# Seven products over halves of the batch in the last layer, with the weights as the moving operand

## The chip, the cores and the metric

One of the eight cores of a Trainium2 chip runs the kernel. The metric is the device time of the core in microseconds; three runs of the kernel before gave 508.38, 509.0 and 509.69.

## The reference

Eight fields of 1024 numbers for each of 512 rows of the batch. Two fields (`not_idx`) are replaced by a two-layer net with a tanh, then pairs of fields go through two more nets, and what no pair takes up is added as it is:

```python
t = jnp.tanh(jax.nn.relu(x_not @ Wn1 + bn1) @ Wn2 + bn2)
iv = field_vectors.at[:, not_idx, :].set(t)
def pair_fuse(pairs, W1, b1, W2, b2):
    v = jnp.concatenate([jnp.take(iv, pairs[:, 0], axis=1), jnp.take(iv, pairs[:, 1], axis=1)], axis=-1)
    return jax.nn.relu(v @ W1 + b1) @ W2 + b2
and_out = pair_fuse(and_pairs, Wa1, ba1, Wa2, ba2)      # two pairs
or_out = pair_fuse(or_pairs, Wo1, bo1, Wo2, bo2)        # one pair
sum_res = and_out.sum(axis=1) + or_out.sum(axis=1) + jnp.einsum('bfh,f->bh', iv, remaining)
return sum_res / count
```

Since the second layers are linear, the last layer is one product: the sum of the two AND hidden rows and the OR hidden rows, 2048 long, by Wa2 over Wo2.

## The kernel before

Every float32 operand is split in two rounded parts, hi and lo, and a product is three matmuls (hi x hi, lo x hi, hi x lo). A **pair** is two blocks of 128 rows of the contraction. For each pair ScalarE writes `w_hi` and `x_hi` (L537, L548), VectorE `w_lo` and `x_lo` (L681, L692), each into a ring of two places that PE frees when the pair of two before is done (`pairs_done`). PE's `pair` (L1004) then runs 24 matmuls: 2 blocks, 4 output blocks, 3 parts, with 128 x 128 weights held and 512 columns of the batch moving.

Layers 0 to 2 (both NOT layers, AND hidden) use seven products over 2 x 2 blocks for eight (`STEPS`, `PER_STEP`, L33): steps 0 to 6, whose operands are blocks or running sums of blocks. Weight sums of steps 1 to 4 are made by DMA: SP loads a block, POOL issues accumulating loads on top of it (`add_block`, L404); step 2's and 3's must wait until the split of the step before has read the place (`w_lo_ready`). Column sums are made by VectorE (`add_columns`, L697), results kept by ScalarE and joined by VectorE.

Then come the OR hidden layer (16 pairs, `OR0`) and the last layer (`OUT0`, 16 pairs, 384 matmuls), both plain products. In the last layer SP loads one 512 KB weight block for each pair into a ring of three (L379), and two halves of the spare field (a field that the remaining sum takes when two NOT indices are equal) between them. The result comes with the output columns on partitions, so `finish` (L946) adds the rest of one block, transposes 32 x 32 squares on VectorE, and SP stores runs of 256 B to 512 B. The rest (`add_rest`, L834) is summed over nine fields on VectorE, two pieces behind each split of the last twelve OR pairs and of the first pairs of the last layer.

SP, POOL, ACT, DVE and PE each run their own list in program order; a wait holds up all that stands behind it on the same list.

## Time and profile before

| What | Value |
|---|---|
| median of 3 runs | 509.0 us (508.38 to 509.69) |
| profiled execution | 508.94 us, span 506.9 us |
| PE busy | 493.9 us, 97% of the span |
| DVE, ACT, POOL busy | 370.6, 223.8, 74.0 us |
| granted TensorE clock, mean | 0.993 |
| DMA, mean | 139 GB/s, 70.69 MB |
| OR layer and last layer | to 413.98 us, 413.98 to 500.94 us |

The profiled execution's time is its span and 2 us around it. Matmuls overlap, so the pace of PE is read from the starts of two matmuls or from a count over a stretch, not from the length of one. The share of a DMA queue is the time of its packets over that of all 16 engines, and it goes over 100% in some stretches, so packets of one engine overlap in time.

### The profile page before, as it was taken

What the parts mean: (1) busy time and instruction counts of PE and PEld (TensorE: products, weight loads), DVE (VectorE), ACT (ScalarE), POOL (GpSimd) and SP (SyncE); (2) the same over time, 40 slices, a digit from 0 to 9 for tenths busy, and PEclk for the clock granted to TensorE, in tenths of its full rate; (3) what the DMA queues carried; (4) which work ended last, traced back from release to release, by engine and by line L of the source; (5) the groups of instructions that cost most, each with busy time, mean ns of one, the idle gap of its engine ahead of it and who ended that gap; (6) DMA issues with size and microseconds to landing.
All of it is one profiled execution on the core that took longest, in us unless ns stands there. A gap on an engine that the chain in (4) does not pass through costs nothing.

```text
span 506.9 us, 5942 instructions
## 1 busy us (share of the span) xinstructions
PE 493.9 (97%) x2134; PEld 401.5 (79%) x2134; DVE 370.6 (73%) x379; ACT 223.8 (44%) x265; POOL 74.0 (15%) x107
## 2 busy tenths in 40 slices
PE   8889999999999999999999999999999999999995
PEld 3667788887888888878888888888888888888884
DVE  4799989657789546485686769675787788886654
ACT  1255466646456635253544635432322263433430
POOL 6000001112000063995250000000000000000000
PEclk9899999999999999999999999999999999999998
DMA  8999207998521799797896225843233296223323
GB/s 158 225 224 212 56 27 174 272 234 163 139 73 41 192 224 210 114 149 111 185 230 166 84 83 129 191 114 108 83 105 103 84 212 162 83 91 117 114 54 83
DMA packets 73645, 70.69 MB, mean 139 GB/s; under 512 B 10592, under 2 KB 49552, under 8 KB 73616
## 3 DMA queue, kind: packets, MB, share of 16 engines
q1 hardware_dynamic: 65184, 57.17, 47.4%
q0 software_dynamic: 7680, 12.61, 14.9%
q10 hardware_dynamic: 752, 0.53, 0.5%
q8 instruction: 17, 0.28, 0.3%
q14 instruction: 12, 0.10, 0.1%
HBM read 68.19 MB, written 2.10 MB: 139 GB/s over the span
## 4 chain that ended last, share of the span: by engine, by line
PE 77%; DVE 7%; DMA 7%; SPq 5%; issue 2%; POOL 1%; ACT 1%; ACTq 0%
PE acc L983 77%; DMA tiles<-in_L_rec_Wa 3%; DMA tiles<-in_L_rec_Wn 3%; SPq L287 2%; SPq L255 2%; DVE w_lo L689 2%; DVE x_lo L694 1%; DVE tiles L744 1%; DVE tiles L651 1%; POOL tiles L418 1%; SPq L125 1%; DVE tiles L961 1%; DVE tiles L957 1%; DVE w_lo L686 1%; DVE tiles L740 0%
## 5 line engine op out<-in xcount | busy, mean ns | idle before, releaser
L983 PE MATMUL acc<-x_hi,w_hi 128*128 128x512 f32 x704 | 274.9, 392 | 5.7 <-DVE x_lo L694 3.5
L983 PE MATMUL acc<-x_lo,w_hi 128*128 128x512 f32 x704 | 274.1, 389 | 0.0
L983 PE MATMUL acc<-x_hi,w_lo 128*128 128x512 f32 x704 | 273.9, 389 | 0.0
L983 PEld LDWEIGHTS acc<-x_hi,w_hi 128*128 128x128 f32 x704 | 132.9, 189 | 37.1 <-issue 9.4
L983 PEld LDWEIGHTS acc<-x_hi,w_lo 128*128 128x128 f32 x704 | 132.3, 188 | 27.5
L983 PEld LDWEIGHTS acc<-x_lo,w_hi 128*128 128x128 f32 x704 | 132.3, 188 | 27.3
L545 ACT CAST w_hi<-w_raw 128x1024 fp32r<-128x1024 f32 x39 | 40.9, 1048 | 112.2 <-PE acc L983 108.8
L689 DVE TENSOR_TENSOR w_lo<-w_raw,w_hi 128x1024 fp32r<-128x1024 f32 x39 | 47.7, 1222 | 55.9 <-ACT w_hi L545 55.9
L694 DVE TENSOR_TENSOR x_lo<-tiles,x_hi 128x1024 fp32r<-128x1024 f32 x68 | 82.9, 1219 | 0.2 <-issue 0.2
L551 ACT CAST x_hi<-tiles 128x1024 fp32r<-128x1024 f32 (+1 forms) x68 | 71.3, 1049 | 8.6 <-DVE tiles L651 4.9
L543 ACT CAST w_hi<-w_raw 128x512 fp32r<-128x512 f32 x48 | 27.4, 619 | 68.1 <-PE acc L983 62.2
L686 DVE TENSOR_TENSOR w_lo<-w_raw,w_hi 128x512 fp32r<-128x512 f32 x48 | 31.0, 687 | 31.7 <-ACT w_hi L543 31.7
L418 POOL DMA_DIRECT2D w_raw<-in_L_rec_Wa x48 | 48.9, 2883 | 23.5 <-DMA w_raw<-in_L_rec_Wa 23.2
L545 ACT CAST w_hi<-tiles 128x1024 fp32r<-128x1024 f32 x19 | 20.0, 1051 | 58.3 <-PE acc L983 39.5
L853 DVE SCALAR_TENSOR_TENSOR landing<-tiles,coef,landing 128x1024 f32<-128x1024 f32 x32 | 39.6, 1279 | 0.0
L689 DVE TENSOR_TENSOR w_lo<-tiles,w_hi 128x1024 fp32r<-128x1024 f32 x19 | 23.2, 1221 | 19.7 <-ACT w_hi L545 19.7
L651 DVE STREAM_TRANSPOSE tiles<-tiles 128x1024 f32<-128x1024 f32 x24 | 29.3, 1233 | 1.7 <-DMA tiles<-in_r_field_vectors 1.7
L418 POOL DMA_DIRECT2D tiles<-in_L_rec_Wa x16 | 17.9, 2651 | 59.5 <-DMA tiles<-in_L_rec_Wa 59.5
L576 ACT ACTIVATE tiles<-tiles,bias 128x512 f32<-128x512 f32 x36 | 23.1, 712 | 4.2 <-DVE tiles L755 4.2
L755 DVE TENSOR_TENSOR tiles<-acc,tiles 128x2048 f32<-128x2048 f32 x9 | 20.3, 2261 | 1.5 <-PE acc L983 1.5
L569 ACT COPY tiles<-acc 128x2048 f32<-128x2048 f32 x9 | 16.8, 1866 | 0.0
L414 POOL DMA_DIRECT2D tiles<-in_L_rec_Wn x3 | 3.7, 1223 | 85.9 <-DMA tiles<-in_L_rec_Wn 74.5
(68 smaller groups left out, 176.9 us busy)
## 6 DMA issues: line engine op xcount, KB each, us to landing
tiles<-in_r_field_vectors SPq DMA_DIRECT2D x48, 256.0 KB, 7.7
w_raw<-in_L_rec_Wo SPq DMA_DIRECT2D x64, 128.0 KB, 2.7
w_raw<-in_L_rec_Wa SPq DMA_DIRECT2D x60, 128.0 KB, 2.8
landing<-in_r_field_vectors SPq DMA_DIRECT2D x24, 256.0 KB, 5.7
w_raw<-in_L_rec_Wa POOLq DMA_DIRECT2D x48, 128.0 KB, 8.0
w_raw<-in_L_rec_Wa SPq DMA_DIRECT2D x8, 512.0 KB, 3.8
w_raw<-in_L_rec_Wo SPq DMA_DIRECT2D x8, 512.0 KB, 3.8
tiles<-in_L_rec_Wn SPq DMA_DIRECT2D x24, 128.0 KB, 6.7
```

The lines of the kernel that those rows point to most:

```text
L418: pool.dma_start(raws[fill.slot][i * Q:(i + 1) * Q], spread_src(WEIGHTS[layer], row0, blk, half_cols(m), i), accum_op=ALU.add).then_inc(w_ ...
L543: ins = nc.scalar.copy(spread(to[:, u, :]), unspread(raw[:, u, :]))
L545: ins = nc.scalar.copy(to, raw)
L551: nc.scalar.copy(xhi[:, ring(m), :], src).then_inc(x_hi_ready, 1)
L576: ins = nc.scalar.activation(to[:, b, :], src, func, scale=-1.0 if m else 1.0, bias=bias[:, layer, m * HB + b:m * HB + b + 1]).then_inc(c_ ...
L651: nc.vector.transpose(to.rearrange("p b (j c) -> p b j c", c=Q), src[:, :, b * Q:(b + 2) * Q].rearrange("p j (b r) -> p b j r", r=Q)).then ...
L686: ins = nc.vector.tensor_tensor(spread(lo[:, u, :]), unspread(raw[:, u, :]), spread(hi[:, u, :]), ALU.subtract)
L689: ins = nc.vector.tensor_tensor(lo, raw, hi, ALU.subtract)
L694: nc.vector.tensor_tensor(xlo[:, ring(m), :], src, xhi[:, ring(m), :].bitcast(F32), ALU.subtract).then_inc(x_lo_ready, 1)
L755: nc.vector.tensor_tensor(to, psum[(even(layer) + step) % 2], to, ALU.add).then_inc(dve_read, 1)
L853: ins = nc.vector.scalar_tensor_tensor(to, src, coef[:, s:s + 1], to, ALU.mult, ALU.add)
L983: return nc.tensor.matmul(banks[:, b, :], w[:, b * P:(b + 1) * P], x_tile, start=start, stop=stop, skip_group_check=True)
```

## The change

The last layer becomes a layer of seven steps like the others, over blocks (k, n, m): k the AND or the OR half of the contraction, n a half of the batch (256 rows), m a half of the output columns. The roles are exchanged: 128 columns of the batch are held and 512 columns of weights move, so that the result has batch rows on partitions. A pair has 12 matmuls (2 blocks, 2 batch blocks, 3 parts), a step four pairs, the layer 28 pairs and 336 matmuls. Names: pair j = 4 step + p.

- Weights: SP loads 20 blocks of 512 KB (steps 0, 1, 4, 5, 6); POOL issues 16 accumulating loads (steps 1 to 4).
- Column sums: POOL issues 16 accumulating transfers from on-chip memory to on-chip memory, 128 x 2 x 256 each, two of the blocks being negated first on ScalarE (`negated`).
- Split rings have four places, two of them new (`w_more`, in the place of field 2).
- The rest: VectorE adds nine fields in a new order (`REST`), 31 of 36 pieces in the OR layer, where also the spare field is now loaded and turned. The sum is turned by four transposes (`turn_rest`), put into batch rows by 16 transfers that SP issues, and added by POOL to the three results that ScalarE keeps (`add_to_kept`); VectorE's `finish` adds the last products to these.
- Stores: 2 KB runs, no transpose behind the last product.

```diff
-PER_STEP = (2, 2, 4)
-FIRST = (0, 14, 28)
+PER_STEP = (2, 2, 4, 4)
 OR0 = 56
 OUT0 = OR0 + 2 * BLK
-PAIRS = OUT0 + 2 * BLK
+FIRST = (0, 14, 28, OUT0)
+PAIRS = OUT0 + STEPS * 4
+OUT_RING = 4
+PART = B // 2
...
-    for n in range(OR0, PAIRS):
-        fill(n, (2, 0, 1)[(n - OR0) % 3], NQ if n < OUT0 else 1, n)
+    for n in range(OR0, OUT0):
+        fill(n, (2, 0, 1)[(n - OR0) % 3], NQ, n)
+    for step, slots, last in ((0, (0, 1, 2, 13), 0), (1, (14, 15, 16, 17), 3), (4, (0, 1, 2, 13), 4),
+                              (5, (14, 15, 16, 17), 5), (6, (0, 1, 2, 13), 6)):
+        for p in range(PER_STEP[3]):
+            fill((3, step, p), slots[p], 1, pair_of(3, last, p))
...
+    w_more = nc.alloc_sbuf_tensor_at("w_more", [P, BLK, HALF], F32R, offset=tiles_at + 2 * BLK * B * 4).ap()
...
+    REST = ([(s, p) for s in (2, 3) for p in range(HB)] + [(SPARE, 0)] + [(4, p) for p in range(HB)]
+            + [(SPARE, 1)] + [(0, p) for p in range(HB)] + [(1, 0), (1, 1), (SPARE, 2), (1, 2), (1, 3), (SPARE, 3)]
+            + [(s, p) for s in (5, 6, 7) for p in range(HB)])
...
+    def out_block(k, n, p):
+        return hid[:, k * BLK + 2 * p:k * BLK + 2 * p + 2, n * PART:(n + 1) * PART]
+    def out_columns(step, p):
+        k, n = {0: (0, 0), 1: (0, 0), 2: (0, 0), 3: (1, 1), 4: (0, 1), 5: (1, 0), 6: (0, 0)}[step]
+        return out_block(k, n, p)
...
+    def out_w(j):
+        r = j % OUT_RING
+        if r < 2:
+            return w_more[:, 2 * r:2 * r + 2, :], w_more[:, HB + 2 * r:HB + 2 * r + 2, :]
+        r -= 2
+        return whi[:, 2 * r:2 * r + 2, :], wlo[:, 2 * r:2 * r + 2, :]
...
+            elif n in (OR0 + 4, OR0 + 11):
+                field_half(SPARE, (n - OR0) // 11)
+        for step in (0, 1, 4, 5, 6):
+            for p in range(PER_STEP[3]):
+                if (step, p) == (0, 3):
+                    sp.wait_ge(x_lo_ready, X_OUT0)
+                    sp.wait_ge(rest_step, REST_DONE[4])
+                load_weights(3, step, p)
+            if step == 4:
+                sp.wait_ge(rest_t_ready, HB)
+                for i in range(NQ):
+                    for q in range(NQ):
+                        sp.dma_start(rest_rows[q * Q:(q + 1) * Q, :, i * P:(i + 1) * P],
+                                     rest_runs[i * Q:(i + 1) * Q, :, q, :]).then_inc(rest_landed, DMA)
+        rows = out.rearrange("(k p) n -> p k n", p=P)
+        for n, (m, half) in enumerate(((1, 1), (0, 1), (0, 0))):
+            sp.wait_ge(res_ready, n + 1)
+            sp.dma_start(rows[:, 2 * half:2 * half + 2, half_cols(m)], kept[m, half]).then_inc(stored, DMA)
+        for t in range(2):
+            sp.wait_ge(res_ready, 4 + t)
+            for part in (slice(0, P // 2), slice(P // 2, P)):
+                sp.dma_start(rows[part, t, half_cols(1)], kept[1, 0][part, t, :]).then_inc(stored, DMA)
...
+            b00, b01, b10, b11 = (out_block(k, n, p) for k in range(2) for n in range(2))
+            to, more = {1: (b00, b01), 2: (b00, b11), 4: (b01, b11), 6: (b00, b10)}[step]
+            if step == 1:
+                pool.wait_ge(x_lo_ready, X_OUT0 + p + 1)
+                pool.wait_ge(negated, 1)
...
+            pool.dma_start(to, more, accum_op=ALU.add).then_inc(out_sums[step, p], DMA)
+        def add_to_kept(n):
+            m, half = ((0, 0), (1, 1), (0, 1))[n]
+            pool.wait_ge(act_read, 9 + n + 1)
+            pool.wait_ge(rest_landed, NQ * NQ * DMA)
+            at = m * HB + 2 * half
+            pool.dma_start(kept[m, half], rest_rows[:, at:at + 2, :], accum_op=ALU.add
+                           ).then_inc(kept_added[n], DMA)
+        for p in range(4):
+            add_block(3, 1, p)
+        for p in range(4):
+            add_out_columns(1, p)
+        for p in range(4):
+            add_block(3, 2, p)
+            add_out_columns(2, p)
+        for p in range(4):
+            add_block(3, 3, p)
+            add_out_columns(4, p)
+        for p in range(4):
+            add_block(3, 4, p)
+            add_out_columns(6, p)
+        for n in (1, 2, 0):
+            add_to_kept(n)
...
+            if n == OR0 + 4:
+                act.wait_ge(and_added, 4)
+                nc.scalar.activation(hid[:, 0:BLK, PART:B], hid[:, 0:BLK, PART:B], ACT.Copy, scale=-1.0
+                                     ).then_inc(negated, 1)
...
+            if step == 0:
                 act.wait_ge(and_added, 4)
+            elif step == 3:
                 act.wait_ge(c_ready, 14 * HB)
+            elif step == 5:
+                act.wait_ge(negated, 2)
+            else:
+                act.wait_ge(out_sums[step, p], DMA)
+        def keep_out(step):
+            act.wait_ge(pairs_done, pair_of(3, step, 3) + 1)
+            if step == 0:
+                act.wait_ge(rest_step, REST_DONE[4])
+            m, n, scale = ((0, 0, inv), (1, 1, minus_inv), (0, 1, inv))[step]
+            nc.scalar.activation(kept[m, n], out_banks(step), ACT.Copy, scale=scale[:, 0:1]
+                                 ).then_inc(act_read, 1)
+        for step in range(STEPS):
+            for p in range(PER_STEP[3]):
+                j = 4 * step + p
+                w_ready(3, step, p)
+                out_places_free(j)
+                nc.scalar.copy(out_w(j)[0], raw_of(3, step, p)).then_inc(w_hi_ready, 1)
+                out_x_ready(step, p)
...
+                ins.then_inc(x_hi_ready, 1)
+                if j in (1, 3):
+                    or_hidden(j // 2)
+                elif j == 5:
+                    act.wait_ge(c_ready, 14 * HB)
...
+                elif p == 2 and step in (1, 2, 3):
+                    keep_out(step - 1)
...
+        FINISH_AFTER = {21: 4, 23: 3, 25: 5}
+        REST_AFTER = (0, 0, 0, 1, 2, 3, 2, 3, 2, 3, 2, 2, 2, 3, 3, 3)
...
+            k = n - OR0
+            if k < 4 or k in (6, 8, 11, 13):
                 turn_field()
+            for _ in range(REST_AFTER[k]):
+                add_rest()
...
+        def turn_rest(p):
+            if p == 0:
+                dve.wait_ge(rest_step, len(REST))
...
+        def finish(step):
+            m, half, scale, added = {3: (0, 1, inv, 2), 4: (1, 1, minus_inv, 1), 5: (0, 0, inv, 0)}[step]
+            dve.wait_ge(pairs_done, pair_of(3, step, 3) + 1)
+            dve.wait_ge(kept_added[added], DMA)
+            nc.vector.scalar_tensor_tensor(kept[m, half], out_banks(step), scale[:, 0:1], kept[m, half],
+                                           ALU.mult, ALU.add).then_inc(res_ready, 1)
+        for step in range(STEPS):
+            for p in range(PER_STEP[3]):
+                j = 4 * step + p
+                n = OUT0 + j
+                w_h, w_l = out_w(j)
+                dve.wait_ge(w_hi_ready, n + 1)
+                nc.vector.tensor_tensor(w_l, raw_of(3, step, p), w_h.bitcast(F32), ALU.subtract
+                                        ).then_inc(w_lo_ready, 1)
+                x_h, x_l = out_x(j)
+                dve.wait_ge(x_hi_ready, X_OUT0 + j + 1)
...
+                ins.then_inc(x_lo_ready, 1)
+                if rest_done[0] < len(REST):
+                    add_rest()
+                elif len(turned_rest) < HB:
+                    turn_rest(len(turned_rest))
+                    turned_rest.append(j)
+                elif j in FINISH_AFTER:
+                    finish(FINISH_AFTER[j])
...
+        def out_triple(j, u, t, banks, start, stop):
+            w_h, w_l = (w[:, u, :] for w in out_w(j))
+            x_h, x_l = (x_tile[:, u, t * P:(t + 1) * P] for x_tile in out_x(j))
+            for n, (a, b) in enumerate(((x_h, w_h), (x_l, w_h), (x_h, w_l))):
+                last = nc.tensor.matmul(banks[:, t, :], a, b, start=start and n == 0, stop=stop and n == 2,
+                                        skip_group_check=True)
+            return last
+        for step in range(STEPS):
+            if step == 0:
+                pe.wait_ge(c_ready, 13 * HB)
+            elif step in (2, 3, 4):
+                pe.wait_ge(act_read, 3 * 3 + step - 1)
+            elif step == 5:
+                pe.wait_ge(c_ready, 14 * HB)
+            elif step == 6:
+                pe.wait_ge(res_ready, 1)
+            banks = out_banks(step)
+            for p in range(PER_STEP[3]):
+                j = 4 * step + p
+                hi_waits(OUT0 + j)
+                lo_waits(OUT0 + j)
...
```

On POOL's list, behind the AND layer (last rows before, with the semaphore that a row waits for). `w_raw` and `tiles` are the places of weights and fields, `weight_pair_landed` a load's semaphore:

```order
L418 DMA w_raw<-in_L0_rec_Wa1 32x2x512 [waits weight_pair_landed2]
L418 DMA w_raw<-in_L0_rec_Wa1 32x2x512 x3
L418 DMA w_raw<-in_L0_rec_Wa1 32x2x512 [waits weight_pair_landed0]
L418 DMA w_raw<-in_L0_rec_Wa1 32x2x512 x3
L418 DMA w_raw<-in_L0_rec_Wa1 32x2x512 [waits weight_pair_landed1]
L418 DMA w_raw<-in_L0_rec_Wa1 32x2x512 x3
L1080 UNCONDITIONAL_BRANCH
```

and now, for the first two steps that need sums (steps 3 to 6 follow in the same manner):

```order
L497 DMA tiles<-in_L0_rec_Wo2 128x2x512 [waits weight_pair_landed14]
L497 DMA tiles<-in_L0_rec_Wo2 128x2x512 [waits weight_pair_landed15]
L497 DMA tiles<-in_L0_rec_Wo2 128x2x512 [waits weight_pair_landed16]
L497 DMA tiles<-in_L0_rec_Wo2 128x2x512 [waits weight_pair_landed17]
L547 DMA tiles<-tiles 128x2x256 [waits columns_negated,x_lo_ready] x4
L497 DMA tiles<-in_L0_rec_Wa2 128x2x512 [waits w_lo_ready]
L547 DMA tiles<-tiles 128x2x256 [waits outputs_ready,x_lo_ready]
L497 DMA tiles<-in_L0_rec_Wa2 128x2x512 [waits w_lo_ready]
L547 DMA tiles<-tiles 128x2x256 [waits outputs_ready,x_lo_ready]
```

POOL had nothing to do in the last two layers and now issues 35 transfers in the last one, the column sums of step 1 behind all four weight blocks of step 1.

On SP's list, where the OR layer ends, before:

```order
L287 DMA w_raw<-in_L0_rec_Wo1 32x2x512 [waits w_lo_ready]
L287 DMA w_raw<-in_L0_rec_Wo1 32x2x512 x3
L379 DMA w_raw<-in_L0_rec_Wa2 128x2x512 [waits w_lo_ready] x3
L255 ISA [waits rest_steps,x_lo_ready]
L255 DMA tiles<-in_r_field_vectors 32x16x128
```

and now:

```order
L316 DMA w_raw<-in_L0_rec_Wo1 32x2x512 [waits w_lo_ready]
L316 DMA w_raw<-in_L0_rec_Wo1 32x2x512 x3
L372 DMA w_raw<-in_L0_rec_Wa2 128x2x512 [waits w_lo_ready] x3
L372 DMA tiles<-in_L0_rec_Wa2 128x2x512 [waits rest_steps,x_lo_ready]
L372 DMA tiles<-in_L0_rec_Wa2 128x2x512 x4
L372 DMA w_raw<-in_L0_rec_Wa2 128x2x512 [waits w_lo_ready] x3
L372 DMA tiles<-in_L0_rec_Wa2 128x2x512 [waits w_lo_ready]
L462 DMA tiles<-tiles 32x8x128 [waits rest_turned]
L462 DMA tiles<-tiles 32x8x128 x15
L372 DMA tiles<-in_L0_rec_Wo2 128x2x512 [waits w_lo_ready] x4
```

The third load still waits for the last OR split; behind it five blocks need no split of this layer, four do, and the rest's 16 transfers stand ahead of the blocks of step 5.

## Rows read from the trace of the kernel before

**Rows 1.** The page of the profile, part 1: busy us (share of the span) xinstructions.
```profile
PE 493.9 (97%) x2134; PEld 401.5 (79%) x2134; DVE 370.6 (73%) x379; ACT 223.8 (44%) x265; POOL 74.0 (15%) x107
```

**Rows 2.** Busy time by stretch (length, then each engine): last layer, the end of the OR layer.
```profile
413.98:500.94 86.96, 86.95 (x384) 71.67 (x382) 62.97 (x74) 33.74 (x49) 0.00 (x0) 1.00 0.38 103
340.00:413.98 73.98, 73.98 (x328) 61.23 (x328) 54.87 (x53) 22.72 (x25) 0.00 (x0) 1.00 0.40 108
```

**Rows 3.** Waits inside the last layer: who waited for whom, us in total, times, longest.
```profile
ACT w_hi L543 <- PE acc L983: 45.5, 15, 3.6
DVE w_lo L686 <- ACT w_hi L543: 20.6, 15, 3.0
```

**Rows 4.** Groups of instructions by shape: busy us, mean ns of one, idle before.
```profile
L545 ACT CAST w_hi<-w_raw 128x1024 fp32r<-128x1024 f32 x39 | 40.9, 1048 | 112.2 <-PE acc L983 108.8 <-DMA w_raw<-in_L_rec_Wn 2.1 <-DMA w_raw<-in_L_rec_Wa 1.2
L543 ACT CAST w_hi<-w_raw 128x512 fp32r<-128x512 f32 x48 | 27.4, 619 | 68.1 <-PE acc L983 62.2 <-DMA w_raw<-in_L_rec_Wn 5.9
L689 DVE TENSOR_TENSOR w_lo<-w_raw,w_hi 128x1024 fp32r<-128x1024 f32 x39 | 47.7, 1222 | 55.9 <-ACT w_hi L545 55.9
L686 DVE TENSOR_TENSOR w_lo<-w_raw,w_hi 128x512 fp32r<-128x512 f32 x48 | 31.0, 687 | 31.7 <-ACT w_hi L543 31.7
L853 DVE SCALAR_TENSOR_TENSOR landing<-tiles,coef,landing 128x1024 f32<-128x1024 f32 x32 | 39.6, 1279 | 0.0
L651 DVE STREAM_TRANSPOSE tiles<-tiles 128x1024 f32<-128x1024 f32 x24 | 29.3, 1233 | 1.7 <-DMA tiles<-in_r_field_vectors 1.7
```

**Rows 5.** Instructions in order of time at the end: start us, us, engine, line.
```profile
500.54 0.39 PE L983 MATMUL acc<-x_hi,w_lo 128*128 128x512 f32 x1
501.07 0.71 DVE L957 SCALAR_TENSOR_TENSOR tiles<-acc,inv,landing 128x512 f32<-128x512 f32 x1
501.81 0.71 DVE L961 STREAM_TRANSPOSE tiles<-tiles 128x512 f32<-128x512 f32 x1
...
502.55 1.99 SPq L388 DMA_DIRECT2D out<-tiles  x4
```

**Rows 6.** DMA issues of the whole run: queue, count, KB each, median us to landing.
```profile
w_raw<-in_L_rec_Wa SPq DMA_DIRECT2D x8, 512.0 KB, 3.8
out<-tiles SPq DMA_DIRECT2D x8, 128.0 KB, 2.5
```

**Rows 7.** The page, part 3: DMA queues, packets, MB, share of 16 engines.
```profile
q0 software_dynamic: 7680, 12.61, 14.9%
```

**Rows 8.** DMA queues from 82 to 92 us: one accumulating block in q0.
```profile
q0 software_dynamic: 272, 0.52, 33.7%
tiles<-in_L_rec_Wn POOLq DMA_DIRECT2D x1, 512.0 KB, 6.0
```

**Rows 9.** DMA queues from 104.5 to 107.5 us: accumulating and plain 2 KB packets together.
```profile
q0 software_dynamic: 209, 0.40, 71.1%
q1 hardware_dynamic: 202, 0.39, 38.8%
```

**Rows 10.** DMA queues from 94.5 to 97 us: plain 2 KB packets alone.
```profile
q1 hardware_dynamic: 496, 0.95, 104.7%
```

**Rows 11.** DMA queues from 107 to 112 us: accumulating packets beside 512 B packets.
```profile
q0 software_dynamic: 402, 0.79, 84.9%
q1 hardware_dynamic: 401, 0.34, 26.7%
```

**Rows 12.** DMA queues from 90 to 93 us: plain 512 B packets alone.
```profile
DMA packets 1287, 0.64 MB, mean 213 GB/s; under 512 B 39, under 2 KB 1287, under 8 KB 1287
```

**Rows 13.** Line 414 (accumulating loads of the second layer) on POOL: issue to landing.
```profile
DMA to landing us min/median/max: 5.7/8.9/13.2
```

**Rows 14.** VectorE in order of time: the last split of the layer ahead.
```profile
404.18 1.23 DVE L689 TENSOR_TENSOR w_lo<-w_raw,w_hi 128x1024 fp32r<-128x1024 f32 x1 [0.69 <-ACT w_hi L545]
```

**Rows 15.** PE near the start, in time; and the granted clock there.
```profile
14.76 3.49 PE L983 MATMUL acc<-x_hi,w_hi 128*128 128x512 f32 x8 [2.00 <-ACT x_hi L551]
...
14.80:18.20 3.40, 3.40 (x9) 2.69 (x10) 3.40 (x4) 1.93 (x2) 0.00 (x0) 0.54 1.22 215
```

220 lines of the change are left out of this document (121 added, 99 removed).

## The prediction

> **What bounds the kernel now.** I read the engine table first [rows 1]: PE is busy 493.9 of 506.9 us, so a change counts by what it does to PE's time or to what PE waits for. Then the last layer's own stretch [rows 2]: 384 matmuls in 86.96 us, PE busy throughout at the full granted clock, so 0.2265 us a matmul and 5.44 us for a pair of 24. The waits there [rows 3] show the reader that everybody is early: ScalarE stood 45.5 us waiting for PE to free a place, VectorE 20.6 us for ScalarE, PE for nobody. DMA share is 0.38. So the stretch lasts as long as its matmuls, and fewer of them would help as long as the suppliers keep up. The suppliers' prices are in the groups by shape [rows 4]. Behind PE lies a tail [rows 5]: the last matmul ends at 500.93, two VectorE operations and four stores follow, the span ends at 506.94: 6.0 us.
>
> **The sum** is made against the profiled execution, 508.94 us, which lies 0.06 under the median of 509.0.
>
> *Matmuls.* 7 steps x 4 pairs x 12 = 336 for 384, same shape: 48 x 0.2265 = **-10.9 us**, and a pair now takes 2.72 us. All of this lies on PE's path.
>
> *Tail.* No transpose stands behind the last addition, and two stores in place of four: 0.14 until VectorE starts, 0.71 for the addition, 0.5 until the second store is issued (1.99 / 4, [rows 5]), 2.5 until it lands [rows 6], and the 0.4 that are left over by the same sum before: 4.3 us for 6.0, **-1.7 us**.
>
> *Splits.* ScalarE needs 1.05 + 0.62 us a pair, VectorE 1.22 + 0.69 [rows 4], which is less than 2.72. In the first five pairs VectorE also adds a rest piece (1.28), 3.19 in all: 5 x 0.47 = 2.4 us behind at most, and the ring of four places covers it. This costs nothing as long as weights and columns arrive; without that cover it would be 2.4 us. Negation, keeping and the three finishes (1.9 us or less each) lie on ScalarE and VectorE in the same slack. New waits: ScalarE's for a column sum has its next weight split behind it, and so VectorE's split and PE's pair; VectorE's first finish stands ahead of the split of pair 22, and PE's step 6 waits for that finish. What they cost hangs on the transfers.
>
> *Moved.* The spare field's two loads and four turns, and 7 more rest additions, go into the OR layer, whose end shows PE without a gap and a DMA share of 0.40 [rows 2]. VectorE needs some 65 us there in the last twelve pairs (splits, turns and additions by [rows 4]; the pairs last 12 x 5.44 = 65.3), so it is full, but a split that is 1 us late has 3 to spare; SP stands for the turn of the first half between two of a ring of three loads. I cost it at nothing for PE; what it delays is the opening below. Without the cover it would be 1 to 2 us.
>
> *Transfers.* Here I leave the cover of DMA share 0.38 [rows 2] behind, because the layer now asks for something else. Before: 16 plain blocks of 512 KB and two halves of a field. Now, in fewer us: 20 plain blocks, 16 accumulating blocks of 512 KB (POOL), 16 accumulating column sums of 256 KB in 1 KB packets, 16 transfers of the rest (4096 packets of 512 B), three accumulations into kept results. Their price in time of all 16 engines:
> - An accumulating block, W: 12.61 MB in 14.9% of 506.9 us [rows 7] is 24 blocks in 75.5 us, 3.15 us. Bounds: a lone block 33.7% of 10 us = 3.37 [rows 8]; beside plain packets 71.1% of 3 us for 0.40 MB, so 2.8 [rows 9].
> - A plain block, L: 0.95 MB in 104.7% of 2.5 us [rows 10] gives 1.4 us alone. Beside W, 0.40 and 0.39 MB go through in 3.0 us [rows 9], 3.93 for a block of each, so L adds 0.78.
> - The rest's 512 B packets beside W: 0.79 MB of W would take 4.75 us alone and took 5.0 with 401 packets of the other queue [rows 11], 0.25 for 401; 4096 of them add 2.6 us. Bounds: 0, and 9.8 us at the 213 GB/s that such packets reach alone [rows 12].
> - A column sum, C, has no row: nothing accumulates from on-chip memory, or in 1 KB packets. Below: 0.7 us, half a plain block, as if adding were free. Above: 3.15 us, as if 256 packets cost the same at any size. By bytes it is half of W, 1.57; by the packet (a 512 B packet costs 16 x 3 us / 1287 = 37 ns, a 2 KB one 86 ns [rows 10, 12], so 1 KB some 53 ns, 0.63 of the large one) 2.0. I take 1.75, between these two, because they are nearest in kind.
>
> So a step's four W and four C take 19.6 us of the engines, and PE wants a step every 10.9. **The transfers become the bound**, from the second step to the fifth. POOL issues them in one order: four W, four C, then W and C in turn. W lands 1.4 us behind its last packet (6.0 - 1.27 - 3.37, with the issue of 1.2 to 1.3 us that a row of line 414 has [rows 8, 13]; the median landing of that line is 8.9).
>
> *The clock of the sum* starts where the last layer starts (413.98 before).
> 1. The first six L that are missing (two of step 0, four of step 1) are released by the last split ahead: it ended at 405.41 [rows 14], -8.6. VectorE now has more ahead of it: in the pairs k = 13 and 14 of the OR layer 6.3 us of work (1.22 + 1.23 + 3 x 1.28; 2 x 1.22 + 3 x 1.28) against 5.44, 1.7 late, less 0.69 of idle time [rows 14]: -7.6. The first packet comes about 1.0 later (3.8 to landing [rows 6] less 1.4 of transfer, some of it ahead): -6.6. The third L holds the first block of step 1 and lands at -1.2; POOL issues W at -0.1. Until then 4.7 L are through. Then 4 W (12.6), 5 L beside them (1.3 left, and those of step 4; 5 x 0.78 = 3.9) and C (1.75): +18.2, landed +19.6, split on ScalarE and VectorE (1.3): step 1 starts at **+20.9** where PE would be there at +10.9.
> 2. From +18.2: 3 C, 12 W, 8 C, 3 C (14 x 1.75 = 24.5; 37.8), the rest 2.6, four L of step 5 3.1: 68.0, so the last W of step 4 is through at +86.2, landed +87.6, split (1.05 + 1.22) at **+89.9**. PE alone would start this pair, the twentieth, at 19 x 2.72 = +51.7.
> 3. Nine pairs are left, 24.5 us: +114.4. Nothing behind holds them: step 6's L are released by +89.9 and have 10 us; the kept accumulation that the first finish waits for is through 4.9 us behind the last W, landed at +92.5, and step 6 starts at +103.5.
> 4. The granted clock: near the start it was 0.54 in 3.4 us behind idle time of PE, 8 matmuls taking 3.49 us, 0.436 each [rows 15]. PE idles now in steps 1 to 4. There it waits anyway; one such stretch in step 5 costs 8 x 0.21 = 1.6: **+116.0**.
>
> 116.0 - 87.0 = +29.0, tail -1.7: 508.94 + 27.3 = **536 us**.
>
> Bounds of this sum: C at 0.7 on its 15 places -16, at 3.15 +21; W -6 (16 x 0.35) or +4; the rest -3 or +7.
>
> **Rivals.**
> *The transfers keep up, faster.* If an accumulating packet held an engine no longer than a plain one, W 1.4 and C 0.7, a step would need 8.4 us and hide. Only the opening is late: -6.6 + 10 x 1.4 + 4 x 1.4 + 0.7 + 1.4 + 1.3 = +16.4 instead of +10.9: 508.94 - 10.9 - 1.7 + 5.5 = **502 us**. It decides where W + C of a pair fall under 2.72. For it: PE waited for none of the 24 W of before, and one accumulating and one plain block do overlap a little [rows 9]. Against: 3.15 us for W alone is over 2.72, in every row that has it [rows 7, 8]. The Trainium skill, "DMA: Bandwidth & Descriptors", section on the anatomy of one SWDGE DMA, fits such a transfer as 2.0 us plus its bytes at 436 GB/s. By that, an estimate of 1.2 us of data for W, this rival would come true; the shortest landing here, 5.7 us [rows 13], is well over its 3.2.
>
> *Packets, not bytes.* If C costs as much as W, 15 x 1.4 = 21 more: **557 us**. For it: 512 B packets reach only 213 of 382 GB/s; against: they do cost less than half a large one.
>
> *The clock stays low.* Between steps 1 and 4 PE has 2.72 us of work in each 4.3. If that is too little to hold the high level, a pair takes 12 x 0.436 = 5.2 us, more than the transfers leave: pairs 5 to 19 take 15 x 5.2 = 78, the twentieth starts at +99 instead of +90, **546 us**. For it: one short idle stretch ahead of the half-clock rows [rows 15]; against: no other such row in the run, and the engine would be busy without a break then, which speaks for a rise. The Trainium skill, "TensorE: Matmul & The Clock Gate", in its table on why this matters, warns of idle gaps between bursts of matmuls; no run here has such a pattern.
>
> That the matmuls don't become fewer is ruled out by the code: 12 in a pair, 28 pairs.
>
> **Chances.** The forecast and its bounds 0.65; packets 0.13; low clock 0.10; keeping up 0.08; within 0.3%, 1.5 us, which is about what a measurement of this kernel can tell from no change, 0.04, where C and W are both at their lowest and overlap with the rest. All but the last two are slower: 0.88 slower, 0.04 same, 0.08 faster. Range: 536 - 16 - 5 = 515 up to 536 + 21 + 6 = 563, which also takes in the two slow rivals and leaves out the fast one.
>
> **What would show it.** Right: PE's idle time in the last layer is released by ScalarE and VectorE splits, and theirs by DMAs that POOL issued; DMA share near 1 from the first step to the fifth, with q0 near all of it; step 1 some 10 us late; the pairs of steps 2 to 4 some 4 to 5 us apart, those of steps 5 and 6 2.72; column sums landing 10 us and more behind their issue. Wrong: landings of W under 4 us, a DMA share under 0.7 there, or a PE without gaps. C is off if 256 KB take much more or less than half of W's share.

## The result, and the profile after

| | kernel before | changed kernel |
|---|---|---|
| median | 509.35 us (4 runs, 508.38 to 510.02) | 545.9 us (4 runs, 544.79 to 546.69) |
| profiled execution, span | 508.94, 506.9 us | 546.39, 544.6 us |
| last layer, first matmul to the end of the last | 87.0 us | 127.1 us (413.39 to 540.48) |
| behind it | 6.0 us | 4.1 us |

The change makes the kernel slower: ratio 1.0742, 95% interval 1.0719 to 1.0765. The forecast was 536 in a range of 515 to 563. Of the two profiled times, the last layer takes 40.1 us more, what lies behind it 1.9 less, and it starts 0.6 earlier: 40.1 - 1.9 - 0.6 = 37.6, where the two times differ by 37.45.

The page's engine table answers to [rows 1]: PE is busy about as long as before, in a longer span.

```profile
PE 495.5 (91%) x2086; PEld 398.4 (73%) x2086; DVE 380.4 (70%) x381; ACT 240.8 (44%) x278; POOL 115.0 (21%) x142
```

The last layer by stretches answers to [rows 2] (length, busy time of PE, PEld, DVE, ACT, POOL, granted clock, DMA share, GB/s):

```profile
413.39:424.00 10.61, 10.61 (x48) 8.81 (x47) 7.97 (x9) 5.61 (x9) 3.63 (x3) 1.00 1.08 329
424.00:436.30 12.30, 0.43 (x2) 0.01 (x1) 2.01 (x3) 2.24 (x3) 5.94 (x5) 0.71 1.08 210
436.30:449.00 12.70, 12.65 (x50) 10.38 (x51) 12.59 (x13) 8.41 (x11) 6.09 (x7) 0.88 1.05 167
449.00:478.00 29.00, 17.03 (x62) 12.70 (x61) 9.31 (x10) 8.88 (x11) 11.99 (x10) 0.86 1.07 189
478.00:495.00 17.00, 10.88 (x36) 7.67 (x34) 3.76 (x5) 5.33 (x7) 5.69 (x5) 0.83 1.08 242
495.00:514.10 19.10, 10.56 (x36) 7.66 (x36) 7.30 (x9) 6.53 (x10) 7.82 (x8) 0.91 1.08 221
514.10:527.00 12.90, 12.85 (x50) 10.53 (x51) 11.62 (x13) 7.74 (x12) 0.00 (x0) 0.87 0.80 223
527.00:540.50 13.50, 13.48 (x60) 10.84 (x58) 6.70 (x8) 3.12 (x4) 0.00 (x0) 1.00 0.11 41
```

Read it from the right: for the first hundred us the DMA share stands at 1.05 to 1.08 where it was 0.38. PE's column has a hole of 12 us behind step 0 and is about 60% full from 449 to 514. Behind 514, where POOL issues nothing more, PE has no gap. From step 2 to the twentieth pair (35.3 to 100.8 us from the layer's first matmul) the pairs lie 6.0 us apart. The bytes a second are lower than in the first stretch, though the engines are just as full: they do dearer work.

Who waited for whom from 410 to 545 us (in total, times, longest) answers to [rows 3]:

```profile
POOL tiles L547 <- issue: 32.5, 15, 4.1
PE acc L1268 <- DVE x_lo L1162: 28.0, 7, 11.9
DVE w_more L1154 <- ACT w_more L802: 23.0, 6, 6.0
...
ACT w_more L802 <- DMA tiles<-in_L_rec_Wo: 12.9, 3, 5.6
ACT w_more L802 <- DMA w_raw<-in_L_rec_Wa: 11.0, 2, 6.3
ACT x_hi L807 <- DMA tiles<-tiles: 10.1, 1, 10.1
```

Followed from PE: it waits for VectorE's split, that for ScalarE's, and ScalarE for a transfer. Before, ScalarE waited for PE. Two places on ScalarE, in order of time, show when the first column sum had landed (434.87) and when the last weight block of step 4 (511.10):

```profile
434.87 0.62 ACT L807 CAST x_hi<-tiles 128x512 fp32r<-128x512 f32 x1 [10.06 <-DMA tiles<-tiles]
...
511.10 1.05 ACT L802 CAST w_hi<-tiles 128x1024 fp32r<-128x1024 f32 x1 [4.14 <-DMA tiles<-in_L_rec_Wa]
```

PE in order of time, at the start of step 1 and at the twentieth pair:

```profile
436.35 0.76 PE L1268 MATMUL acc<-w_more,x_hi 128*128 128x512 f32 x1 [11.92 <-DVE x_lo L1162]
...
514.15 0.54 PE L1268 MATMUL acc<-w_hi,x_hi 128*128 128x512 f32 x1 [2.73 <-ACT x_hi L805]
514.49 0.63 PE L1268 MATMUL acc<-w_hi,x_lo 128*128 128x512 f32 x1
514.92 0.63 PE L1268 MATMUL acc<-w_lo,x_hi 128*128 128x512 f32 x1
...
518.11 0.39 PE L1268 MATMUL acc<-w_hi,x_lo 128*128 128x512 f32 x1
518.33 0.39 PE L1268 MATMUL acc<-w_lo,x_hi 128*128 128x512 f32 x1
```

Minus 413.39 that is +21.5 for the first sum, +23.0 for step 1, +97.7 for the last block, +100.8 for the twentieth pair. The last four rows also show the clock: behind this gap matmuls start 0.43 us apart (514.49 to 514.92), half speed, and some eight later 0.22 again (518.11 to 518.33). From 514.1 to 517.5 the granted clock is 0.55.

Between the two landings, from 434.9 to 511 us, the DMA queues were (packets, MB, share of the 16 engines):

```profile
q0 software_dynamic: 7063, 10.00, 81.8%
q1 hardware_dynamic: 5996, 5.27, 24.6%
```

That is 62.2 us of all engines for POOL's accumulations and 18.7 for SP's plain ones, 81.0 us in 76.1, so 4.9 us of it overlap.

### The profile page after: what moved, and what is told of

It is laid out like the page before. It is cut to its first block, busy times and chain, and to the rows that moved or that the text cites. A ratio compares the mean times of both kernels' runs of the same rounds, so it can differ in the third digit from the quotient of the medians.

```text
span 544.6 us, 5967 instructions
## 1 busy us (share of the span) xinstructions
PE 495.5 (91%) x2086; PEld 398.4 (73%) x2086; DVE 380.4 (70%) x381; ACT 240.8 (44%) x278; POOL 115.0 (21%) x142
## 4 chain that ended last, share of the span: by engine, by line
PE 65%; DMA 10%; DVE 9%; issue 7%; POOL 4%; SPq 3%; ACT 1%; POOLq 0%; ACTq 0%
PE acc L1183 59%; DMA tiles<-in_L_rec_Wa 6%; PE acc L1268 5%; DMA w_raw<-in_L_rec_Wa 2%; DVE landing L1036 2%; POOL tiles L497 2%; DVE w_lo L866 2%; SPq L316 2%; POOL tiles L547 1%; DMA tiles<-in_L_rec_Wn 1%; DMA tiles<-tiles 1%; SPq L280 1%; DVE x_lo L871 1%; DVE w_lo L1154 1%; POOL tiles L504 1%
## 5 line engine op out<-in xcount | busy, mean ns | idle before, releaser
L1183 PE MATMUL acc<-x_hi,w_hi 128*128 128x512 f32 x576 | 224.8, 393 | 5.0 <-DVE x_lo L871 2.4
L1183 PE MATMUL acc<-x_lo,w_hi 128*128 128x512 f32 x576 | 224.4, 390 | 0.0
L1183 PE MATMUL acc<-x_hi,w_lo 128*128 128x512 f32 x576 | 224.3, 389 | 0.0
L1183 PEld LDWEIGHTS acc<-x_hi,w_hi 128*128 128x128 f32 x576 | 108.7, 189 | 31.2 <-issue 8.4
L1183 PEld LDWEIGHTS acc<-x_lo,w_hi 128*128 128x128 f32 x576 | 108.4, 188 | 22.3
L1183 PEld LDWEIGHTS acc<-x_hi,w_lo 128*128 128x128 f32 x576 | 108.3, 188 | 22.5
L671 ACT CAST w_hi<-w_raw 128x1024 fp32r<-128x1024 f32 x39 | 41.1, 1054 | 110.4 <-PE acc L1183 105.2
L871 DVE TENSOR_TENSOR x_lo<-tiles,x_hi 128x1024 fp32r<-128x1024 f32 x52 | 63.4, 1219 | 0.0
L1268 PE MATMUL acc<-w_more,x_hi 128*128 128x512 f32 x112 | 40.0, 426 | 21.4 <-DVE x_lo L1162 21.3
L1268 PEld LDWEIGHTS acc<-w_more,x_hi 128*128 128x128 f32 x112 | 23.1, 206 | 28.8 <-issue 23.7
L1268 PE MATMUL acc<-w_hi,x_hi 128*128 128x512 f32 x56 | 24.3, 433 | 17.2 <-DVE x_lo L1159 7.8
L866 DVE TENSOR_TENSOR w_lo<-tiles,w_hi 128x1024 fp32r<-128x1024 f32 x19 | 23.2, 1221 | 19.6 <-ACT w_hi L671 19.5
L547 POOL DMA_DIRECT2D tiles<-tiles x16 | 19.2, 1199 | 32.5 <-issue 32.5
```

Source lines behind the costliest of these rows:

```text
L547: pool.dma_start(to, more, accum_op=ALU.add).then_inc(out_sums[step, p], DMA)
L671: ins = nc.scalar.copy(to, raw)
L866: ins = nc.vector.tensor_tensor(lo, raw, hi, ALU.subtract)
L871: nc.vector.tensor_tensor(xlo[:, ring(m), :], src, xhi[:, ring(m), :].bitcast(F32), ALU.subtract).then_inc(x_lo_ready, 1)
L1183: return nc.tensor.matmul(banks[:, b, :], w[:, b * P:(b + 1) * P], x_tile, start=start, stop=stop, skip_group_check=True)
L1268: last = nc.tensor.matmul(banks[:, t, :], a, b, start=start and n == 0, stop=stop and n == 2, skip_group_check=True)
```

## The experiments

Chips differ by some tenths of a per cent, so each kernel has the kernel before beside it on its own chip: 507.2 us for e1 to e4, 507.9 for e5 to e8 (one run each, as of these kernels), medians of 508.25 (14 runs) for e9 to e11 and 507.87 (17) for e12. The changed kernel stood beside 509.35. Runs of one kernel on one chip spread over 3 to 5 us (505.02 to 507.82 for e12, 509.75 to 514.82 for e10), so a difference of 1 or 2 us between single runs tells nothing by itself. The table gives where four points of the last layer lie, in us from its first matmul, read from PE's instructions in order of time. With PE alone they would be 10.9, 51.7, 65.3 and 76.2.

| kernel | step 1 | 20th pair | step 6 | end | time |
|---|---|---|---|---|---|
| changed kernel | 23.0 | 100.8 | 116.0 | 127.1 | 545.9 |
| e1 no rest rows | 22.7 | 88.2 | 101.9 | 113.0 | 533.1 |
| e2 column sums on VectorE | 13.0 | 65.0 | 82.5 | 93.5 | 511.5 |
| e3 column sums first | 14.3 | 99.6 | 113.4 | 124.4 | 542.3 |
| e4 no weight sums | 10.9 | 51.7 | 68.3 | 79.4 | 497.5 |
| e5 column sums on GpSimd | 18.5 | 75.0 | 92.9 | 103.9 | 522.2 |
| e6 rest late, no second load | 18.5 | 88.8 | 110.4 | 121.5 | 540.3 |
| e7 = e5, e6 and e3's order | 15.9 | 74.2 | 95.4 | 106.5 | 525.6 |
| e8 = e7, step 2 on GpSimd | 15.6 | 75.9 | 98.6 | 109.7 | 528.7 |
| e9 = e2, no second load | 13.0 | 65.9 | 84.6 | 95.6 | 513.4 |
| e10 = e9, kept sums on VectorE | 13.0 | 65.4 | 80.3 | 91.8 | 510.8 |
| e11 = e10, rest spread | 10.9 | 57.4 | 77.9 | 88.9 | 508.2 |
| e12 = e11, rest behind loads | 10.9 | 59.1 | 75.2 | 86.9 | 506.5 |

The theory: the sixteen DMA engines are full, and whatever passes through them between step 1 and step 5 adds its time. Rivals: the order and latency of POOL's list; the granted clock; the rest being as cheap as forecast.

### What passes through the engines: e1 to e4

**e1**, the rest's transfers left out:

```diff
             if step == 4:
                 sp.wait_ge(rest_t_ready, HB)
-                for i in range(NQ):
-                    for q in range(NQ):
-                        sp.dma_start(rest_rows[q * Q:(q + 1) * Q, :, i * P:(i + 1) * P],
-                                     rest_runs[i * Q:(i + 1) * Q, :, q, :]).then_inc(rest_landed, DMA)
...
```

> Left out: the 16 transfers that turn the rest into rows (4096 packets of 512 B); the kept results get whatever stands in their place. Theory (the sixteen DMA engines are the bound from step 1 to step 5, and whatever passes through them in that stretch adds its own time): the other queue carried the rest and six plain blocks in 449 to 495 us, beside accumulations that by themselves would have held the engines for most of it; the rest's part is about 9 us, so 546 - 9 = 537 us, the twentieth pair 9 us earlier and the DMA share still over 1.0 up to there. Rival 1 (the prediction's own price for the rest, 2.6 us, is right and the time above the forecast comes from elsewhere, the order of POOL's list or the granted clock): 543 us. Rival 2 (latency of POOL's list is the bound, not throughput): 546 us, no change.

533.1 us; with 2 us for the chip (its kernel before was at 507.2) that is 10 to 11 less than the changed kernel, where 9 were expected, and the twentieth pair comes 12.6 us earlier. The prediction's 2.6 for the rest falls, and so does the rival by which nothing changes. From its first column sum (435.25) to its last block of step 4 (499.2), 64.0 us, the queues were:

```profile
q0 software_dynamic: 7134, 10.06, 95.4%
q1 hardware_dynamic: 1634, 3.15, 14.7%
```

61.0 and 9.4 us. So 9.3 us of q1 and 1.2 of q0 are gone, and the overlap rose from 4.9 to 6.4 us: 12.0 us in all, where the stretch became 12.1 shorter.

**e3**, POOL's list in another order:

```diff
         for p in range(4):
             add_block(3, 1, p)
-        for p in range(4):
             add_out_columns(1, p)
```

> The same result and the same transfers; only POOL's list is changed, a column sum of step 1 right behind each weight block of step 1. Theory (throughput): step 1 starts some 9 us earlier (three weight blocks of 3 us no longer stand ahead of the first column sum), but the last weight block of step 4 gets through the engines at the same time, so the twentieth pair moves by under 1 us and the time stays at 545 to 546.5 us. Rival (the order and the latency of POOL's list are the bound): the 9 us of the start are kept to the end, 537 us.

Step 1 starts 8.7 us earlier, the twentieth pair 1.2, the end of the layer 2.7, and the time is 542.3, about 1.5 less by the chip's own reference; under 1 us at the pair and no change of the time were expected. Most of what the order gains at the start is lost again by the twentieth pair, so the rival's 9 us fall: the order is not the bound.

**e4**, the weight sums left out (`add_block(3, ...)` is dropped four times):

```diff
-                if step in (1, 2, 3, 4):
+                if step in (1, 2, 3, 4) and layer < 3:
                     act.wait_ge(w_summed[fill.slot], SUMS[layer, step, p])
```

> Left out: the 16 accumulating weight blocks of the last layer; its splits take the plain block that stands there, so PE, ScalarE and VectorE do the same work. Theory: 16 x 3 = 48 us less in the DMA engines; what is left, ten plain blocks ahead of step 1 (15 us), 16 column sums (28), six to ten more plain blocks and the rest (18), comes to about PE's own 2.72 us a pair, so the layer goes nearly at PE's pace: 508.9 - 10.9 - 1.7 = 496.3 us plus a late opening of up to 4 us, 497 to 501 us, with the granted clock back at about 1.0. Rival (the column sums alone, or the granted clock, hold PE back): 515 us or more, PE's gaps behind column sums.

497.5 us: PE keeps its own pace up to the twentieth pair, to the tenth of a us, with all else in place. The page's engine table, and the queue of the column sums from 416 to 436 us, where q0 holds nothing but column sums:

```profile
PE 483.3 (98%) x2086; PEld 391.5 (79%) x2086; DVE 379.7 (77%) x381; ACT 240.4 (48%) x278; POOL 95.8 (19%) x126
```

```profile
q0 software_dynamic: 2400, 2.31, 75.5%
```

15.1 us for 2.31 MB, 8.8 sums of 0.262 MB: 1.71 us a sum, forecast 1.75 (plain packets in q1 ran beside them). Matmuls and tail of the forecast are also confirmed here: PE's end without waits would make it 508.9 - 10.9 - 1.7 = 496.3; 3.2 us are lost in step 5, and this chip is 2 us faster.

**e2**, the column sums on VectorE:

```diff
-            pool.dma_start(to, more, accum_op=ALU.add).then_inc(out_sums[step, p], DMA)
+            nc.vector.tensor_tensor(to, to, more, ALU.add).then_inc(out_sums[step, p], 1)
...
                 ins.then_inc(x_lo_ready, 1)
+                if step < 4:
+                    add_out_columns((1, 2, 4, 6)[step], p)
```

> The same result, with the 16 column sums as VectorE additions behind the x split of pairs 0 to 15 in place of accumulating transfers. Theory: 16 x 1.75 = 28 us less through the DMA engines, of which one lies ahead of step 1 and 14 or 15 in steps 1 to 4; VectorE pays 16 x 0.7 = 11 us, but needs at most 1.9 + 1.3 + 0.7 = 3.9 us a pair, as long as a weight block with the plain loads beside it. So 546 - 26 = 520 us, step 1 about 3 us earlier, still over the 509 of before as 16 weight blocks of 3 us, ten plain blocks and the rest stay in the engines. Rival 1 (VectorE becomes the bound instead): every one of the first pairs 3.9 us with the rest and the turns behind, the gain halves: 530 us or more, with ScalarE and PE waiting for VectorE's splits. Rival 2 (the granted clock near 0.86 holds PE): less than 10 us are gained.

511.5 us, 32 to 34 less; the theory had 26. The traces show where the surplus comes from. From the layer's first matmul to 3 us ahead of the twentieth pair, q0 holds the engines for 77.0 us in the changed kernel and for 46.9 here, q1 for 28.1 and 20.3. The 30 us of q0 are the column sums and slightly cheaper weight blocks (2.9 us each for 3.0). The 8 us of q1 are between five and six plain blocks of steps 5 and 6: the changed kernel moved them ahead of its twentieth pair, e2 moves them behind it. One addition costs VectorE 0.69 us (x15, group by shape):

```profile
L1128 DVE TENSOR_TENSOR tiles<-tiles 128x512 f32<-128x512 f32 x15 | 10.4, 690 | 1.1
```

The stretches show both limits at once, VectorE nearly without idle time up to 452, the DMA share over 1.0 all along:

```profile
425.00:440.00 15.00, 11.97 (x48) 8.70 (x48) 14.42 (x16) 10.63 (x12) 5.13 (x5) 1.00 1.12 217
440.00:452.00 12.00, 11.27 (x49) 9.04 (x50) 11.45 (x14) 5.86 (x8) 4.47 (x4) 1.00 1.03 184
452.00:464.00 12.00, 10.12 (x43) 7.50 (x42) 7.28 (x9) 5.60 (x7) 3.61 (x3) 1.00 1.09 202
```

So what the first rival says of VectorE is true from the third pair to the tenth (pairs 3.7 us apart), though not its 530 us; behind them, with VectorE idle for over a third of the time, the theory holds.

### Another engine for the sums: e5, e7, e8

**e5**, on GpSimd itself:

```diff
-            pool.dma_start(to, more, accum_op=ALU.add).then_inc(out_sums[step, p], DMA)
+            nc.gpsimd.tensor_tensor(to, to, more, ALU.add).then_inc(out_sums[step, p], 1)
...
```

> The same result, with the 16 column sums as additions on GpSimd itself, in POOL's list where the accumulating transfers stood. Theory (throughput of the DMA engines): they carry the same as with the sums on VectorE, where their share was 1.03 to 1.12 from the start of the layer to step 6, so the time is within 3 us of that kernel's 511.5: 509 to 514 us. Rival 1 (what held that kernel was VectorE, 3.7 us a pair in the first three steps): 500 to 505 us. Rival 2 (an addition on GpSimd is so slow, over 2.5 us, or slows VectorE so much, that POOL's list or VectorE sets the pace): over 516 us, PE's gaps behind column sums from POOL.

522.2: the theory's 509 to 514 is missed, rival 2 holds. VectorE in order of time, then POOL:

```profile
423.51 6.48 DVE L1156 TENSOR_TENSOR w_more<-tiles,w_more 128x1024 fp32r<-128x1024 f32 x1 [3.29 <-ACT w_more L804]
...
435.71 2.39 DVE L1156 TENSOR_TENSOR w_lo<-tiles,w_hi 128x1024 fp32r<-128x1024 f32 x1
438.02 0.68 DVE L1164 TENSOR_TENSOR x_lo<-tiles,x_hi 128x512 fp32r<-128x512 f32 x1
438.62 1.23 DVE L1138 STREAM_TRANSPOSE tiles<-landing 128x1024 f32<-128x1024 f32 x1
439.78 2.40 DVE L1156 TENSOR_TENSOR w_lo<-tiles,w_hi 128x1024 fp32r<-128x1024 f32 x1
```

```profile
423.48 5.42 POOL L549 TENSOR_TENSOR tiles<-tiles 128x512 f32<-128x512 f32 x4
...
435.25 1.75 POOL L549 TENSOR_TENSOR tiles<-tiles 128x512 f32<-128x512 f32 x1
438.56 1.20 POOL L497 DMA_DIRECT2D tiles<-in_L_rec_Wa  x1 [1.55 <-DVE w_lo L1156]
439.33 1.76 POOL L549 TENSOR_TENSOR tiles<-tiles 128x512 f32<-128x512 f32 x1
```

GpSimd's addition ends at 437.0; VectorE's split, dispatched at 435.71, ends 1.1 us behind that, which is the whole 1.22 of a split less 0.1. It stood until GpSimd was through. A pair so costs 4.1 us while the DMA share is only 0.90 (430.8 to 462 us) and VectorE shows no idle time. The first split of step 1 met four additions in a row and took 6.48 us. The twentieth pair comes 10.0 us later than in e2: 5.5 stand at the start of step 1 already, about what that split lost, and 4.2 come in steps 1 and 2. The Trainium skill, "SBUF — State Buffer", section "SBUF: two separate sides", states such a lock of a shared port pair, held for a whole instruction, also for VectorE operations with two on-chip inputs against a GpSimd one that reads; these rows agree with it.

**e7** adds two edits that are also e6's (below) and e3's order of POOL's list, and **e8** makes step 2's weight sums on GpSimd too:

```diff
+            if layer == 3 and step == 2:
+                nc.gpsimd.tensor_tensor(raws[fill.slot], raws[fill.slot], raws[FILLS[3, 0, p].slot], ALU.add
+                                        ).then_inc(w2_added, 1)
...
```

> The same result: column sums on GpSimd (each of step 1 right behind the weight block of its pair in POOL's list), the rest behind step 5's loads, no second load of step 4's blocks. Theory: 28 + 9 + 6 = 43 us less through the DMA engines ahead of the twentieth pair, which leaves 16 weight blocks of 3.0 and two to six plain blocks of 1.5, some 55 us from the start of the layer, against PE's 51.7 for that pair; so PE sets the end again or is a few us late: 498 to 504 us, faster than the 509 of before by over 1%. Rival (GpSimd's additions or VectorE set the pace, or the rest's late landing now holds step 6): over 506 us, with PE's gaps behind POOL, VectorE or the kept results.

> As the kernel with the column sums on GpSimd, the rest behind step 5's loads and no second load of step 4's blocks, and step 2's four weight sums also made on GpSimd, from the block that step 0 left on chip. Theory: 4 x 3 = 12 us less through the DMA engines, about 45 us where PE needs 51.7 for the twentieth pair: PE sets the end, 496 to 500 us, by 0 to 4 us better than without. Rival (GpSimd, at twice an addition of 128x512 for each of these, stands in the way of step 2, or slows VectorE): slower than without.

525.6 and 528.7, both misses. Fewer transfers gain nothing here: VectorE and GpSimd in turns set the pace (pairs 4.0 us apart in steps 1 and 2 of e7, 5.0 in step 1 of e8). From the twentieth pair to step 6 e7 takes 3.3 us more than e5, where the late rest stands in the way.

### Less for the engines, other ends: e6, e9 to e12

**e6**, the rest's transfers behind step 5's loads, and no second load of step 4's blocks:

```diff
-        for step in (0, 1, 4, 5, 6):
+        for step in (0, 1, 5, 6):
...
-            if step == 4:
+            if step == 5:
                 sp.wait_ge(rest_t_ready, HB)
...
-            if step in (1, 4):
+            if layer == 3 and step == 4:
+                pool.wait_ge(w_lo_ready, pair_of(3, 0, p) + 1)
+            elif step in (1, 4):
```

> The same result, column sums by transfer as in the change; the 16 rest transfers go behind step 5's four loads instead of ahead of them, and step 4 accumulates onto the block that step 0 left in its four places, so its four loads are gone. Theory with the prices of the changed kernel's trace (4096 packets of the rest 9.2 us, a plain block 1.5 us beside accumulations): 9.2 + 4 x 1.5 = 15 us less in the bound stretch, 546 - 15 = 531 us (528 to 534). With the prices of the prediction (2.6 and 4 x 0.78): 5.7 less, 540 us. If a load or the rest were hidden beside accumulations: 546 us.

540.3, as if the forecast's prices were right; but the twentieth pair comes 12.0 us earlier, near the theory's 15. More than half of that is lost again behind it (step 6 starts 5.6 us earlier): VectorE's first finish waits for the kept result's transfer, with the splits of pair 22 behind it. VectorE in order of time:

```profile
512.84 1.28 DVE L1151 SCALAR_TENSOR_TENSOR tiles<-acc,minus_inv,tiles 128x1024 f32<-128x1024 f32 x1 [8.01 <-DMA tiles<-tiles]
514.04 1.21 DVE L1160 TENSOR_TENSOR w_lo<-tiles,w_hi 128x1024 fp32r<-128x1024 f32 x1
```

By the time alone this run would have told for the wrong price.

**e9** is e2 without the second load (edit as in e6, the rest behind step 1's loads, which is where it stood).

> The same result: column sums on VectorE, and step 4 accumulates onto the blocks that step 0 left, so its four plain loads are gone; the rest still goes ahead of step 5's loads. Theory: the kernel with the column sums on VectorE (511.5 us where the kernel before took 507.2) had the DMA engines full from the start of the layer to step 6; four plain blocks of 1.5 us less are 6 us less, but in its first three steps VectorE's 3.7 us a pair would hold PE as well, so 2 to 6 us are gained: 505.5 to 509.5 on such a chip, within 0.5% of the kernel before. Rival (VectorE alone sets the pace there, and the loads of step 4 were beside it): no gain, 511.5.

513.4 us (4 runs; 1.0112 of before, 1.0066 to 1.0157): no gain, the rival. From 425 to 440 VectorE is full and the DMA share falls below 1, and POOL now waits for VectorE's splits to free the places:

```profile
425.00:440.00 15.00, 12.10 (x49) 8.88 (x50) 14.48 (x17) 9.24 (x12) 5.09 (x5) 1.00 0.93 147
```

```profile
POOL tiles L503 <- DVE w_more L1150: 11.0, 4, 3.6
```

**e10** adds the rest's rows to the kept results on VectorE, **e11** spreads the last additions of the rest:

```diff
                 elif j in FINISH_AFTER:
                     finish(FINISH_AFTER[j])
+                elif j in (20, 22, 24):
+                    add_to_kept((1, 2, 0)[(j - 20) // 2])
```

```diff
-                if rest_done[0] < len(REST):
+                if j in (1, 3, 5, 7, 9):
                     add_rest()
-                elif len(turned_rest) < HB:
+                elif j > 9 and len(turned_rest) < HB:
```

> As the kernel with column sums on VectorE and no second load, and the rest's rows are also added to the three kept results on VectorE (in pairs 20, 22 and 24, 1.3 us each) in place of three accumulating transfers (8 us of the DMA engines, 11 us from issue to landing). Theory: the first finish, for which step 6 waits, then needs only the rest's landing, so PE's wait of some 5 us ahead of and in step 6 goes, less some 1 us for VectorE's three additions: 3 to 5 us better than without, 501 to 505, faster than the kernel before by some 0.5 to 1%. Rival (the rest's own late landing holds the first finish): under 1 us better.

> As the kernel with the kept results added on VectorE, and the last five additions of the rest in every second pair (1, 3, 5, 7, 9) instead of the first five, its turns in pairs 10 to 13. Theory (VectorE, with 1.9 + 0.7 + 1.3 = 3.9 us in each of pairs 0 to 4, against 2.72 of PE and 3.0 of a weight block, sets the pace at the start): 2 to 3 us of that go, against the rest landing some 4 us later: 1 to 3 us better than without. Rival (weight blocks set the pace from step 1 on): no difference, or slower by the later rest.

510.8 (5 runs, 1.0078, 1.0039 to 1.0117) and 508.2 (10 runs, 1.0011, 0.9993 to 1.0029), 2.6 and 2.5 us better than the kernel ahead of each. The runs of e9 and of e10 spread over 4 to 5 us, so e10's 2.6 is not clear of noise by the times; by the profiled executions step 6 starts 4.3 us earlier, the 3 to 5 expected. Its time of 501 to 505 was missed, as e9 stood higher than thought. e11 is within its theory's 1 to 3. In e11 PE has no gap until the seventh pair, VectorE being the pace; what is left is a wait in step 5 (ScalarE, waits view):

```profile
ACT w_more L772 <- DMA tiles<-in_L_rec_Wo: 14.9, 5, 9.2
```

**e12** puts the rest behind step 5's loads again, and the kept sums and finishes one pair later:

```diff
-            if step == 1:
+            if step == 5:
                 sp.wait_ge(rest_t_ready, HB)
...
-        FINISH_AFTER = {21: 4, 23: 3, 25: 5}
+        FINISH_AFTER = {22: 4, 24: 3, 26: 5}
...
```

> As the kernel with the rest's additions in every second pair (508.2 us, the kernel before 508.25), with the 16 rest transfers behind step 5's four loads on SP instead of ahead of them, and each kept addition and finish one pair later (21 to 26). Theory: there the twentieth pair started at +57.4 of the layer and step 5 at +64.3, its second pair 5.0 later: 6.5 us of PE idle, behind a ScalarE split that stood 9.2 us for step 5's first block, queued behind 4096 packets of the rest. That goes; four loads ahead of the rest land it some 4 us later, which the pair of delay covers. 508.2 - 5 = 503 us (501.5 to 505), faster than the kernel before by 0.6 to 1.3%. Rival (the rest's late landing now holds the kept additions, VectorE's splits behind them and step 6): 507 to 510 us, with VectorE waiting for the rest in pair 21.

506.5 us (12 runs, 505.02 to 507.82): 0.9971 of the kernel before, 0.9957 to 0.9984. The wait of 9.2 us is gone, step 5 starts at +61.9 for +64.3, and 3.9 us of wait for the rest came in its place, ahead of the first kept addition (VectorE in order of time):

```profile
478.19 1.22 DVE L1130 TENSOR_TENSOR tiles<-tiles 128x1024 f32<-128x1024 f32 x1 [3.89 <-DMA tiles<-tiles]
```

So 1.8 us came of the 5 expected; the wait that the rival named is there, but smaller than it thought. It beats both kernels, the one before by 0.3%, about what can be told. Of the 10.9 us of matmuls saved, 0.1 is left in the layer (86.9 us for 87.0, by the profiled executions): PE still waits, for VectorE's splits and for weight blocks, and how these share the loss was not taken apart. What e12 gains is about the 1.6 us by which its tail is shorter (4.4 for 6.0).

## Why the prediction was right, and which term was off

*The bound.* Right: from step 1 to step 5 the engines are full, PE waits through the splits for POOL's transfers, and it has no gap behind the twentieth pair. e4 agrees: without the weight sums the same splits, column sums and rest let PE keep its own pace up to that pair. Of the signs that were named, two were off in size: pairs lay 6.0 us apart, not 4 to 5, and column sums landed at a median of 7.2 us behind their issue, not 10 and more.

*Matmuls, splits, tail.* The end of the layer lies 26.3 us behind the start of the twentieth pair, forecast 26.1 with the half clock; the tail takes 4.1 us, forecast 4.3. These rows answer to [rows 5]:

```profile
540.09 0.39 PE L1268 MATMUL acc<-w_lo,x_hi 128*128 128x512 f32 x1
540.52 0.75 DVE L1176 SCALAR_TENSOR_TENSOR tiles<-acc,minus_inv,tiles 128x512 f32<-128x512 f32 x1 [0.61 <-PE acc L1268]
```

*Accumulations.* Right: 12 W and 14 C in the stretch were priced at 37.8 + 24.5 = 62.3 us, and q0 took 62.2; counted by the size of the packets in the trace, 37.0 and 24.5. With q0 to itself C is 1.71 (e4). So the open price of C, which made most of the range, was a good one. The rival by which accumulating packets cost no more than plain ones is out. The Trainium skill's fit in "DMA: Bandwidth & Descriptors", section on the anatomy of one SWDGE DMA, would give 1.2 us of data for W, an estimate, and 3.2 to landing. These runs differ: W held the engines for 3.1 us, and none of the 16 landed in under 6.7.

*The term that was mis-sized* is what plain packets add beside accumulating ones: 0.78 us for a block and 2.6 us for the whole rest. In the stretch of item 2 they were to add 5.7 us (the rest and four blocks). q1 took 18.7, and only 4.9 us of all that overlapped: 62.2 + 18.7 - 4.9 = 76.0 against 68.0. A count was off as well: 5.27 MB less the rest's 2.1 are six blocks, the four of step 5 and two of step 6, which SP issued from 496.15 on and which the sum had behind the stretch at no cost. The parts, where one kind is alone in q1, from 449 to 478 us (rest) and from 489 to 501 us (plain blocks):

```profile
q1 hardware_dynamic: 3882, 1.87, 28.5%
...
q1 hardware_dynamic: 678, 1.30, 31.3%
```

8.3 us for 1.87 MB is 9.3 us for the rest's 2.1 MB, as much as left q1 in e1 (the count of 3882 has some packets of a few bytes in it); 3.76 us for 1.30 MB is 1.5 us a block, about the 1.4 it takes alone [rows 10]. If the overlap is taken off all of q1 alike, 4.9 of 18.7, the rest added 6.8 us for 2.6, the four blocks 4.6 for 3.1 and the two uncounted ones 2.3.

Item 1 came 1.9 us late, the first sum at +21.5 for +19.6. Its plain blocks also took 1.5 us each, its four W only 2.8. POOL issued the first W at +0.9 for -0.1, and up to +5.3 q0 moved nothing while plain packets filled the engines. What each of these did to the 1.9 us was not separated. The whole error in the layer is 1.9 there, 76.2 - 68.0 = 8.2 in item 2, 0.8 from the last landing to the pair, 0.2 behind: 11.1, which is 127.1 - 116.0.

The rows had it. In [rows 9] q1's share of 38.8% of 3 us for 0.39 MB is 1.56 us a block, and the two shares add up to 1.10. I took the block's price as the difference between the pair of them, 3.93, and W's mean of 3.15, but W had cost only 2.8 in that very row; against that the block adds 1.1, and 1.1 is what one added here. So a saving of W in that row was credited to the block, and W did not save it again in the stretch (37.0 us for 12). In [rows 11] likewise: 26.7% of 5 us for 401 packets is 1.3 us, which I set at 0.25. That row was also misread: 0.34 MB in 401 packets is 850 B each, so they were not all of 512 B.

*The clock.* The rival that it stays low fell: the granted clock was 0.83 to 0.91 in steps 2 to 4 and back at 1.00 from 527. From step 1 to the twentieth pair PE has ten gaps of over 0.6 us. Behind six of them four or more matmuls start 0.43 us apart; behind the other four none does, though one of these is 3.2 us long. The gap of 2.7 us ahead of the twentieth pair, the one that counts, is among the six, and its pair took 4.41 us: 1.7 more than 2.72, forecast 1.6. The size was right; that this gap would bring it had some luck.

*Order.* The sum followed POOL's list as it is written; e3 shows that its order sets when step 1 starts and hardly more: 8.7 us there came to 1.2 at the twentieth pair and 1.5 in the time.

Left open: why a W costs 2.8 us in some stretches and 3.1 in others, and why POOL's first W began to move only 4.4 us behind its issue.

## What to carry to other kernels

Where a queue becomes full, price each kind of packet by its queue's share of a stretch, add the shares of everything that passes, and divide by the share that both reach together (1.05 to 1.12 here); a difference against another row's price of the first transfer credits the second with whatever the first happened to save. Count, too, which later loads will be issued inside the stretch. An accumulating transfer is no free adder: 512 KB held the engines for about 3 us, twice a plain load, so each of the 16 pairs that need one asks more of them than the 2.72 us that its matmuls last. And moving work off a full queue pays only until the next engine is full: in e2 it was VectorE for the first ten pairs, and four more edits gained 1% in all.

## What the runs showed of the hardware

- Adding on chip by transfer, 256 KB in 1 KB packets, takes 1.71 us of all 16 engines (e4), a bit over half of an accumulating 512 KB from memory (3.1 in the changed kernel). The same addition takes VectorE 0.69 us (e2); on GpSimd one is recorded with 1.75 us, and four in a row took 5.42 (e5).
- Plain packets beside accumulating ones save little: 1.5 us of the engines for a 512 KB block, 9.3 for 4096 packets of 512 B, and both queues together reached a share of 1.05 to 1.12.
- A GpSimd addition of two on-chip tiles and a VectorE split do not run side by side: the split grew from 1.22 to 2.4 us beside one addition, and to 6.48 beside four (e5).
- POOL's issue of an accumulating transfer stood up to 5.9 us, ahead of a weight block, without a wait that the profile shows while earlier ones were in the queue; ahead of the column sums it stood 32.5 us in 15 gaps. That the queue holds it back is likely, and was not shown.
